# Attention over 64 head pairs: scores of the next pair issued before the tail of the last

## The edit

TensorE and VectorE now run one pair apart from themselves: each issues the scores (or their evacuation, mask and bias) of pair g, and only then the transposes, the products with V and the copies of pair g - 1. The exponentials get four buffers `pb` in place of two, one per combo, and the grouped queries have one buffer in place of two. ScalarE's loop keeps its order (four exponentials, then the two stores of the same pair), with other waits ahead of the exponentials. Blocks that only moved are cut.

```diff
-            qng = [sb(f"b_qng{i}", [128, NH * 256], BF16) for i in range(2)]
-            qpg = [sb(f"b_qpg{i}", [128, (NH // 2) * 256], BF16) for i in range(2)]
+            qng = [sb("b_qng0", [128, NH * 256], BF16)]
+            qpg = [sb("b_qpg0", [128, (NH // 2) * 256], BF16)]
...
-            pb = [sb(f"b_pb{i}", [128, S], BF16) for i in range(2)]
+            pb = [sb(f"b_pb{i}", [128, S], BF16) for i in range(4)]
...
                 for gi in range(8):
-                    kb.wgm(e, "p", f"b_smmd_{(gi - 2) * 8 + 7}_1")
+                    kb.wgm(e, "p", f"b_smmd_{(gi - 1) * 8 + 7}_1")
...
             def b_tensor(e):
-                for gi in range(8):
+                def emit_s(gih):
...
+                def emit_trpv(gih):
...
+                for gih in range(64):
+                    emit_s(gih)
+                    if gih > 0:
+                        emit_trpv(gih - 1)
+                emit_trpv(63)
...
             def b_vec(e):
-                for gi in range(8):
+                def emit_evac(gih):
...
+                            if c == 0:
+                                kb.wgm(e, "a", f"b_exp_{gih - 1}_{combo}")
...
+                def emit_tail(gih):
...
+                for gih in range(64):
+                    emit_evac(gih)
+                    if gih > 0:
+                        emit_tail(gih - 1)
+                emit_tail(63)
...
                             kb.wgm(e, "v", f"b_bias_{gih}_{combo}")
-                            if hh == 1:
-                                kb.wgm(e, "p", f"b_trd_{gih}_{combo - 1}")
-                            else:
-                                kb.wgm(e, "p", f"b_trd_{gih - 1}_{combo + 1}")
-                            kb.inc(e.activation(pb[s_][:, 0:nc_ * 512],
+                            kb.wgm(e, "v", f"b_linv_{gih - 1}_{combo}")
+                            kb.wgm(e, "p", f"b_trd_{gih - 1}_{combo}")
+                            kb.inc(e.activation(pb[combo][:, 0:nc_ * 512],
                                                 srow[combo][:, 0:nc_ * 512], AF.Exp,
                                                 bias=bias[combo][:], scale=1.0,
                                                 accum_out=ell[combo][:]), "a")
```

More of the change, by code:

```diff
@@ L897, in b_sync @@
                 for gi in range(8):
-                    kb.wgm(e, "p", f"b_smmd_{(gi - 2) * 8 + 7}_1")
+                    kb.wgm(e, "p", f"b_smmd_{(gi - 1) * 8 + 7}_1")
                     sq_ = f"q{gi % 2}"
                     kb.inc(e.dma_start(
-                        out=r3(qng[gi % 2][:], NH),
+                        out=r3(qng[0][:], NH),
                         in_=dr3(qnscr)[:, :, gi * 256:(gi + 1) * 256]), sq_, 16)
                     kb.inc(e.dma_start(
-                        out=r3(qpg[gi % 2][:], NH // 2),
+                        out=r3(qpg[0][:], NH // 2),
                         in_=dr3(qpscr)[:, :, gi * 256:(gi + 1) * 256]), sq_, 16)
@@ L933, in b_tensor @@
             def b_tensor(e):
-                for gi in range(8):
+                def emit_s(gih):
+                    gi, hp = gih // 8, gih % 8
                     nc_ = ncount(gi)
[L936 to L961, removed]
-                                         skip_group_check=True)
[L963 to L982, removed]
-                                    else:
[L984 to L1007, removed]
@@ new lines, in emit_s @@
+                    kb.wgm(e, f"q{gi % 2}", f"b_q_{gi}")
+                    for hh in range(2):
+                        kb.wgm(e, f"k{hp % 2}{hh}", f"b_k_{gih}_{hh}")
+                    for c in range(nc_):
+                        for s_ in range(2):
+                            for hh in range(2):
+                                combo = s_ * 2 + hh
+                                prev = (f"b_sev_{gih}_{c - 1}_{combo}" if c > 0 else
+                                        f"b_sev_{gih - 1}_{ncount((gih - 1) // 8) - 1}_{combo}"
+                                        if gih > 0 else None)
+                                if prev:
+                                    kb.wgm(e, "v", prev)
+                            qe = qpg[0]
+                            base = hp * 256 + s_ * 128
+                            kv_c = slice(c * 512, (c + 1) * 512)
+                            for hh in range(2):
+                                h = 2 * hp + hh
+                                qn_t = qng[0][:, h * 256 + s_ * 128:h * 256 + (s_ + 1) * 128]
+                                e.matmul(ps_s[s_ * 2 + hh][:], qn_t,
+                                         kbuf[hp % 2][hh][:, kv_c],
+                                         start=True, stop=False,
+                                         skip_group_check=True)
+                            e.matmul(ps_s[s_ * 2][:], qe[0:64, base:base + 128],
+                                     kro[0:64, kv_c], start=False, stop=True,
+                                     skip_group_check=True)
+                            mm_ = e.matmul(ps_s[s_ * 2 + 1][:],
+                                           qe[64:128, base:base + 128],
+                                           kro[64:128, kv_c], start=False, stop=True,
+                                           skip_group_check=True)
+                            kb.inc(mm_, "p")
+                            kb.mark(f"b_smm_{gih}_{c}_{s_ * 2}", "p")
+                            kb.mark(f"b_smm_{gih}_{c}_{s_ * 2 + 1}", "p")
@@ new lines, in emit_s @@
+                    kb.mark(f"b_smmd_{gih}_0", "p")
+                    kb.mark(f"b_smmd_{gih}_1", "p")
+                def emit_trpv(gih):
+                    gi, hp = gih // 8, gih % 8
+                    nc_ = ncount(gi)
+                    combo_order = [0, 2, 1, 3]
+                    for ci_, combo in enumerate(combo_order):
+                        s_, hh = combo // 2, combo % 2
+                        kb.wgm(e, "v", f"b_pn_{gih}_{combo}")
+                        for bq in range(nc_):
+                            if bq < 2:
+                                pc_ = (combo_order[ci_ - 1] if ci_ > 0 else 3)
+                                pg_ = gih if ci_ > 0 else gih - 1
+                                pn_ = ncount(pg_ // 8) if pg_ >= 0 else 1
+                                kb.wgm(e, "v", f"b_ptev_{pg_}_{pc_}_{pn_ - 1}")
+                            else:
+                                kb.wgm(e, "v", f"b_ptev_{gih}_{combo}_{bq - 2}")
+                            for u in range(4):
+                                kc = bq * 4 + u
+                                mm_ = e.transpose(
+                                    ps_pt[bq % 2][:, u * 128:(u + 1) * 128],
+                                    pb[combo][:, kc * 128:(kc + 1) * 128], i16[:])
+                            kb.inc(mm_, "p")
+                            kb.mark(f"b_tr_{gih}_{combo}_{bq}", "p")
+                        kb.mark(f"b_trd_{gih}_{combo}", "p")
+                        if s_ == 1:
+                            kb.wgm(e, "v", f"b_ptev_{gih}_{2 + hh}_{nc_ - 1}")
+                            kb.wgm(e, "v", f"b_ptev_{gih}_{0 + hh}_{nc_ - 1}")
+                            kb.wgm(e, f"v{hp % 2}{hh}", f"b_v_{gih}_{hh}")
+                            kb.wgm(e, "v", f"b_oev_{gih - 1}_{hh}")
+                            ptr = ptb[:].rearrange("p (s c q) -> p c s q",
+                                                   s=2, c=32, q=128)
+                            for kc in range(nc_ * 4):
+                                mm_ = e.matmul(ps_pv[hh][:],
+                                               vbuf[hp % 2][hh][:, kc * 128:(kc + 1) * 128],
+                                               ptr[:, kc],
+                                               start=(kc == 0),
+                                               stop=(kc == nc_ * 4 - 1))
+                            kb.inc(mm_, "p")
+                            kb.mark(f"b_pv_{gih}_{hh}", "p")
@@ L1009, in b_vec @@
+                for gih in range(64):
[3 more added lines that the diff above has]
+                emit_trpv(63)
             def b_vec(e):
-                for gi in range(8):
+                def emit_evac(gih):
+                    gi, hp = gih // 8, gih % 8
                     nc_ = ncount(gi)
[L1012 to L1023, removed]
-                        for combo in range(4):
[L1025 to L1037, removed]
-                        if hp == 7:
-                            kb.mark(f"b_maskd_{gi}", "v")
-                        combo_order = [0, 2, 1, 3]
-                        for ci_, combo in enumerate(combo_order):
-                            s_, hh = combo // 2, combo % 2
-                            kb.wgm(e, "a", f"b_exp_{gih}_{combo}")
-                            kb.inc(e.reciprocal(linv[combo][:], ell[combo][:]), "v")
-                            kb.mark(f"b_linv_{gih}_{combo}", "v")
-                            kb.selfw(e, "v")
-                            kb.inc(e.tensor_scalar(pb[s_][:, 0:nc_ * 512],
```

(73 more changed lines are left out.)

## What the kernel has to compute

```python
scores = jnp.einsum('bqhd,bkhd->bhqk', q, k) * scale      # 16 heads, d = 128 + 64 (rope)
causal = jnp.tril(jnp.ones((seq_len, seq_len), dtype=bool))
scores = jnp.where(causal[None, None], scores, -jnp.inf)
probs = jax.nn.softmax(scores.astype(jnp.float32), axis=-1).astype(q.dtype)
out = jnp.einsum('bhqk,bkhd->bqhd', probs, v)
...
return out @ wo.T
```

## The kernel as it stood

| what | value |
|---|---|
| time, median of 2 runs | 7939.9 us (7874.16 to 8005.65) |
| the profiled execution's own time | 7588.38 us |
| its span (slowest core) | 7586.8 us |
| attention phase in it | about 2490 to 5245 us |
| busy in 2490 to 5245 | VectorE 1728.08, TensorE 1584.02, ScalarE 588.90 us |
| mean granted TensorE clock, whole span / this stretch | 0.781 / 0.68 |

### Its profile

How to read it: one execution, slowest core, us unless ns; L and a number is a source line. 1 busy time by engine, 2 the same in 40 slices (tenths; PEclk the granted TensorE clock), 3 DMA queues, 4 the chain that set the end, 5 groups by cost and what they waited for, 6 DMA issues and landing times.

```text
span 7586.8 us, 69863 instructions; the slowest of 8 cores (7521.5 to 7586.8 us)
## 1 busy us (share of the span) xinstructions
PE 4890.9 (64%) x23736; PEld 2306.5 (30%) x23736; DVE 3188.4 (42%) x7402; ACT 1118.2 (15%) x1169; POOL 275.7 (4%) x220
## 2 busy tenths in 40 slices
PE   3445443217777345555565665664979999899988
PEld 1111111212222122223333333332434444344444
DVE  3454544524555556666666666664100011110011
ACT  1111111210000121212212222221011110011100
POOL 0000000000000000000000000000011110011100
PEclk9667676558888556666676677766989999999999
DMA  4221111571000222212222323223267888887888
GB/s 94 54 61 50 49 57 49 141 154 27 30 30 29 66 55 59 69 52 82 60 75 61 81 64 89 58 69 63 100 100 72 78 91 127 126 77 74 86 115 116
DMA packets 1126586, 567.31 MB, mean 75 GB/s; under 512 B 902240, under 2 KB 1074400, under 8 KB 1117920
## 3 DMA queue, kind: packets, MB, share of 16 engines
q0 software_dynamic: 556416, 169.36, 21.7%
q1 hardware_dynamic: 331744, 280.16, 13.2%
q10 hardware_dynamic: 238080, 113.33, 5.6%
HBM read 618.82 MB, written 113.25 MB: 96 GB/s over the span
## 4 chain that ended last, share of the span: by engine, by line
PE 49%; DVE 29%; issue 8%; DMA 5%; ACTq 3%; ACT 3%; another core or an unknown queue 3%; DVEq 1%; POOL 0%; SPq 0%; POOLq 0%
DVE b_srow L1019 9%; PE c_psd L1266 8%; PE c_psg L1248 8%; PE c_psu L1253 7%; PE b_pspv L1001 6%; PE b_pspt L987 5%; DVE b_ptb L1057 4%; ACTq L580 3%; PE b_pswo L1132 3%; DVE b_pb L1047 3%; PE a2b_psmm L768 2%; PE a2b_psmm L777 2%; DVE b_srow L1028 2%; PE a_psmm L447 2%
## 5 line engine op out<-in xcount | busy, mean ns | idle before, releaser
L987 PE MATMUL b_pspt<-i,b_pb 128*128 128x128 bf16 x4608 | 572.7, 294 | 902.7 <-DVE b_pb L1047 796.4
L1079 ACT ACTIVATE b_pb<-b_srow,b_bias 128x512 bf16<-128x512 f32 (+7 forms) x256 | 566.9, 2214 | 2137.2 <-DVE b_bias L1035 1848.9
L1019 DVE TENSOR_SCALAR_CACHE_REDUCE b_srow<-b_pss 128x512 f32<-128x512 f32 x1152 | 724.4, 687 | 55.6 <-PE b_pss L963 55.1
L987 PEld LDWEIGHTS b_pspt<-i,b_pb 128*128 128x128 bf16 x4608 | 403.0, 127 | 1084.9 <-issue 1063.3
L1248 PE MATMUL c_psg<-c_xn,c_gw 128*128 128x512 bf16 x2816 | 640.1, 381 | 48.8 <-DMA c_uw<-upT 48.7
L1266 PE MATMUL c_psd<-c_hdn,c_dw 128*128 128x512 bf16 x2816 | 654.5, 397 | 23.4 <-DMA c_dw<-downT 18.7
L1057 DVE COPY b_ptb<-b_pspt 128x512 bf16<-128x512 bf16 x1152 | 483.6, 424 | 370.3 <-PE b_pspt L987 367.2
L1253 PE MATMUL c_psu<-c_xn,c_uw 128*128 128x512 bf16 x2816 | 636.5, 379 | 0.0
L1289 DVE TENSOR_TENSOR c_hdn<-c_sg,c_su 128x512 bf16<-128x512 f32 x176 | 121.8, 692 | 1149.9 <-ACT c_su L1327 1149.9
L1001 PE MATMUL b_pspv<-b_ptb,b_vb 128*128 128x256 bf16 x2304 | 466.8, 389 | 101.0 <-DVE b_ptb L1057 101.0
L956 PE MATMUL b_pss<-b_kb,b_qng 128*128 128x512 bf16 x1152 | 368.0, 402 | 191.9 <-DVE b_srow L1019 165.0
(11 more groups left out here) (124 smaller groups left out, 4712.8 us busy)
## 6 DMA issues: line engine op xcount, KB each, us to landing
c_gw<-gateT POOLq DMA_DIRECT2D x88, 512.0 KB, 7.8
c_uw<-upT POOLq DMA_DIRECT2D x88, 512.0 KB, 10.0
c_dw<-downT POOLq DMA_DIRECT2D x32, 1408.0 KB, 20.9
a_xbuf<-xb SPq DMA_DIRECT2D x32, 1024.0 KB, 5.9
kscr<-a_kst ACTq DMA_DIRECT2D x128, 128.0 KB, 1.9
vscr<-a_vst ACTq DMA_DIRECT2D x512, 32.0 KB, 1.6
a_xbuf<-x_own SPq DMA_DIRECT2D x16, 1024.0 KB, 6.7
xfscr<-a_xfstg ACTq DMA_DIRECT2D x64, 256.0 KB, 4.1
```

Source lines behind the costliest of these rows:

```text
L987: mm_ = e.transpose(ps_pt[bq % 2][:, u * 128:(u + 1) * 128], pb[s_][:, kc * 128:(kc + 1) * 128], i16[:])
L1019: kb.inc(e.tensor_scalar(srow[combo][:, c * 512:(c + 1) * 512], ps_s[combo][:], SCALE, None, ALU.mult, ALU.max, accum_out=mxb[combo][:, c: ...
L1079: kb.inc(e.activation(pb[s_][:, 0:nc_ * 512], srow[combo][:, 0:nc_ * 512], AF.Exp, bias=bias[combo][:], scale=1.0, accum_out=ell[combo][:] ...
```

## Measured

The kernel now needs 6.3% more time.

The change made the kernel slower: the ratio of the time after to the time before is 1.0632, 95% interval 1.0585 to 1.0679. The medians of all runs are 8192.69 us after (11 runs) and 7886.44 us before (10 runs).

What follows compares the result with a forecast made beforehand. VectorE was taken to set the attention stage's pace, with ScalarE's exponentials newly on the path. A loss of 464 us, less 7.7 us and some 15 us, made about +440 us: 8380 us, range 8200 to 8500.

Steps and rivals of the forecast that it cites:

- ScalarE's order of work: Attention stage: storing pair g before exponentiating pair g+1 puts four exponentials on the path once per pair, 464 us.
- hiding the exponentials gains little: Attention stage: VectorE stood idle for ScalarE only 7.7 us, so hiding the exponentials cannot gain much.
- VectorE's waits for the product with V: Attention stage: these waits, like those for the transposes, stay, as TensorE's order follows VectorE's; no size given.
- first-chunk evacuations wait for exponentials: Attention stage, 62 pairs: evacuations wait for exponentials behind the output copy; 549 + 20 - 105 = 464 us.
- wait at the reciprocal: Attention stage: VectorE's existing wait for ScalarE goes away, saving 7.7 us.
- later evacuations wait for scores: Attention stage: later chunks find their scores ready, saving some 15 us.
- 20 us of semaphore gaps: Attention stage, 62 pairs: about 20 us added to the 549 us of exponentials on the path.
- a saving of 1.7 us per pair: Attention stage, 62 pairs: deducted from the wait for exponentials before first-chunk evacuations, 105 us in all.
- The single query buffer: Attention stage: the buffer reloads under a tail, so nothing was counted for it.

## Review

### Why the prediction was right

**The cause is ScalarE's order of work, and it is shown.** The change moved VectorE's evacuation of a pair's scores (their copy out of PSUM) ahead of the tail of the pair before (its normalising, its transposed tiles and its output copies), but ScalarE still stored a pair's output before it exponentiated the next pair. The store waits for the copy that ends the tail, so the four exponentials came behind the tail, and the next evacuation, which overwrites their score rows, waited for them. VectorE waited 468.4 us for ScalarE at this place, none of it before. With only the store moved behind the next pair's exponentials this wait was 0 and the attention phase took 2740.7 us, against 3264.5 us with the change as it was and 2761.5 us before it. With one exponential more per pair, 141.7 us of work in sum, the wait grew by 142 us and the phase by 152 us while the store stood ahead, and the phase did not grow (2739.8 us) when the store stood behind.

**That hiding the exponentials gains little was right.** VectorE had waited only 7.7 us for them in the phase, and with the store moved, when they are fully hidden, the phase is 21 us shorter than before. The work that bounds the phase is VectorE and TensorE in turn: VectorE's waits for the product with V (514.2 us with the store moved, 522.6 us before) and for the transposes (362.5 and 367.2 us) stay, since both engines have the same order of work.

**The sum, term by term.** The forecast was +440 us on 7939.9 us, a ratio of 1.055; the measured ratio is 1.0632, some 480 us of about 7600 us. The absolute median after, 8192.69 us, lies 7 us under the range of 8200 to 8500 us, because later runs of the kernel before were faster too than the two known then. The terms in the phase, from VectorE's rows on one core of each kernel, whose phases are 496 us apart (2766.8 and 3263.0 us):

| term | forecast, us | measured, us |
|---|---|---|
| first-chunk evacuations wait for exponentials | +464 | +468.4 |
| wait at the reciprocal | -7.7 | -3.3 (7.7 to 4.4) |
| later evacuations wait for scores | -15 | +13.8 (55.1 to 68.9) |
| output copies wait for the product with V | none | +4.6 (522.6 to 527.2) |
| busy time of the evacuations | none | +12.8 (724.4 to 737.2) |
| sum | +441 | +496 |

The exponentials, the term that carries the sum, came out within 5 us. So close a hit is partly luck: the term holds 20 us of semaphore gaps for which the forecast gave no row, and a saving of 1.7 us per pair taken from one pair. The last row of the table before the sum is no slower evacuation (688 ns in the mean, 687 ns before). That fewer of them, broken up by waits, follow each other so closely that they overlap is inferred from the two sums.

**The step that failed is the -15 us for later chunks whose scores would be ready.** The wait for scores did not shrink by 15 us, it grew by 13.8 us, which is 29 of the 55 us between the two sums. Later chunks' scores cannot be ready: the four PSUM tiles are the only ones, and each is freed by the evacuation that waits. So TensorE too stood still, and then ran slower. This is the timeline of TensorE after, at a pair with eight chunks; L955 is a score product:

```profile
5440.06 0.59 PE L955 MATMUL b_pss<-b_kb,b_qng 128*128 128x512 bf16 x2
...
5453.49 1.01 PE L955 MATMUL b_pss<-b_kb,b_qng 128*128 128x512 bf16 x2 [11.65 <-DVE b_srow L1026]
...
5457.18 1.01 PE L955 MATMUL b_pss<-b_kb,b_qng 128*128 128x512 bf16 x2 [2.14 <-DVE b_srow L1026]
```

The two products before the wait took 0.59 us, and those after standing idle for 11.65 us took 1.01 us. The view by stretches (busy us and count of each engine, then the granted clock, the share of time that transfers took, GB/s) shows the same for the wait and the rest of the evacuations, after, and then for the evacuations of a pair at eight chunks before:

```profile
core 0: us, PE busy (x) PEld busy (x) DVE busy (x) ACT busy (x) POOL busy (x), PEclk, DMA share, GB/s
5440.80:5456.10 15.30, 2.60 (x10) 0.45 (x8) 2.04 (x7) 14.77 (x8) 0.00 (x0) 0.66 0.66 210
5456.10:5475.90 19.80, 14.14 (x52) 2.96 (x52) 18.40 (x58) 0.11 (x2) 0.00 (x0) 0.83 0.00 0
```

```profile
4913.60:4934.00 20.40, 13.77 (x62) 3.34 (x60) 20.08 (x64) 0.00 (x0) 0.00 (x0) 1.00 0.28 61
```

The granted clock was 1.00 throughout the evacuations before, the level of 2.4 GHz, and 0.66 and 0.83 after, a mixture with 1.2 GHz. The Trainium skill, page "TensorE: Matmul & The Clock Gate", section "Part 1: The HAM clock gate", states that the clock is set by how busy the array has recently been, at 1.2 GHz when idle and 2.4 GHz when busy; the rows agree, with 0.59 us before the idle time and 1.01 us behind it. Over the phase the granted clock fell from 0.68 to 0.64, and the score product of 512 columns rose from 402 to 482 ns in the mean. The kernel with one exponential more per pair and the store ahead shows the same, 0.63 and 486 ns (the whole phase after, then that kernel, columns as above):

```profile
2469.00:5732.00 3263.00, 1712.00 (x9216) 849.35 (x9216) 1740.28 (x4864) 571.10 (x513) 0.00 (x0) 0.64 0.20 55
```

```profile
2495.00:5904.00 3409.00, 1693.50 (x9141) 844.18 (x9216) 1740.73 (x4864) 718.68 (x641) 0.00 (x0) 0.63 0.19 52
```

That it was the clock which made the waits for scores longer is read from the rows and was not tried by itself.

**The store's wait holds back what stands behind it.** ScalarE stood idle before the exponentials for over 2600 us in the phase, and the bias of one pair lay ready 46 us (from 5395 to 5441 us) before its first exponential began. With the store moved behind the exponentials this was 10 us (from 4939 to 4949 us), in which the exponential waits for the tail's work on the pair before; so some 36 us of the 46 are the store's. The Trainium skill, page "PSUM — Partial Sum Buffer", section "Engine vs sequencer instructions", states that the queues of ScalarE, VectorE and GpSimd are strictly first in, first out; the 46 and the 10 us agree with it.

**The single query buffer** was counted as free. With the store moved back it was still single, and that kernel was no slower than before (7573.28 us beside 7589.89 and 7612.34 us), so it cost nothing that can be seen.

### What to carry to other kernels

When two engines are pipelined against each other by one step, every third engine that serves both has to be shifted too: go through its program and ask of each wait, a store's as well, whether what it waits for has now moved behind work that others need. An engine that is idle for four fifths of a phase can still be the path, if its idle time is spent in a wait that stands ahead of urgent work. And before such a pipeline is built, look at how long the engine that sets the pace waits for what is to be hidden: here that was 7.7 us of some 2760 us.

### What the runs showed of the hardware

TensorE's clock answered to a stall that lies on other engines: with VectorE held up 7.6 us per pair in the mean (468.4 us over the 62 pairs whose evacuation waits for exponentials behind a tail), the granted clock over the phase fell from 0.68 to 0.64 (to 0.63 with one exponential more per pair), and it was 0.69 when the stall went. And ScalarE did not slow VectorE beside it: with ScalarE busy 733 us in place of 592 us in the phase, at the same time as VectorE's tail, the tail's copies out of PSUM stayed at 424 ns and its normalising at 820 ns in the mean.
